# Graph network layer with dense attention on one core: turned blocks, moves and the turn of the mixed values are rescheduled

### What does this kernel compute?

```python
q = jnp.einsum('ni,hio->hno', h, Wq)
k = jnp.einsum('ni,hio->hno', h, Wk)
v = jnp.einsum('ni,hio->hno', h, Wv)
e = leaky_relu(jnp.einsum('hed,hed->he', q[:, src], k[:, dst]), 0.2)
seg_max = segment_max(e, dst)
ex = jnp.exp(e - seg_max[:, dst])
denom = segment_sum(ex, dst)
alpha = ex / jnp.maximum(denom, 1e-09)[:, dst]
out = segment_sum(alpha[..., None] * v[:, src], dst)
```

### What does the change do?

Before, the 25 blocks of a tile are turned as 4, 4, 4 in the last three steps of the next tile and 4, 3, 3, 3 in the first four steps of the one after. Now they are turned as 3, 3, 2 in the last three steps of the next tile and 4, 4, 4, 4, 1 in the first five of the one after. ScalarE moves four blocks of a tile (0, 4, 5, 7) where it moved nine, so VectorE moves 21 where it moved 16. In the first five steps VectorE makes one move between its two log additions. The mixed values are turned in the last step (index 6), where they were turned ahead of the scoring of step 5, and they take a place of their own in the round of the three banks. The products with the values have lists of their own. ScalarE's wait for a free rise buffer becomes one for each half in step 0, and GpSimd takes the halves in the other order in step 5.

```diff
-    VALUES = ((12, 13, 14, 15), (16, 17, 18), (19, 20, 21), (22, 23, 24), (0, 1, 2, 3), (4, 5, 6, 7), (8, 9, 10, 11))
-    LATE = 4
-    BY_ACT = (0, 2, 3, 4, 6, 7, 8, 10, 11)
+    TURNS_OLD = ((8, 9, 10, 11), (12, 13, 14, 15), (16, 17, 18, 19), (20, 21, 22, 23), (24,), (), ())
+    TURNS_NEW = ((), (), (), (), (0, 1, 2), (3, 4, 5), (6, 7))
+    SUMS_OLD = ((3, 4, 5, 6, 7), (8, 9, 10, 11, 12), (13, 14, 15), (16, 17, 18, 19, 20), (21, 22, 23, 24), (), ())
+    SUMS_NEW = ((), (), (), (), (), (0, 1, 2), ())
+    MIX_STEP = LAST
+    MIX_AFTER = 6
+    COPY_STEP = 4
+    SWAPPED = LAST - 1
+    BETWEEN = 5
+    BY_ACT = (0, 4, 5, 7)
...
+        bank_turn = lambda a: a if a <= MIX_AFTER else a + 1
+        before_in_bank = {bank_turn(a): a for a in range(TILES)}
+        mixed = probsT[:, (MIX_AFTER + 1) % 3, 0:D]
...
+        def blocks(old, new, t, u, g):
+
+            return ([(t - 2, u, a) for a in old[g] if has(t - 2)] + [(t - 1, 1 - u, a) for a in new[g] if has(t - 1)])
...
+            def wait_bank(t, place):
+
+                if place == MIX_AFTER + 4:
+                    pe.wait_ge(finished, t + 1)
+                    wait_moved(pe, t, before_in_bank[place - 6])
+                elif place >= 3:
+                    wait_moved(pe, t, before_in_bank[place - 3])
+                elif not (known(t) and t == 0):
+                    wait_moved(pe, t - 1, (23, 24, 22)[place])
...
-                    if g == LATE + 1 and has(t - 2):
-                        turn_mixed(t - 2)
                     if has(t):
                         score_group(t, u, g)
...
+                    turns = blocks(TURNS_OLD, TURNS_NEW, t, u, g)
+                    for of, of_u, a in turns:
+                        if a <= MIX_AFTER or g != MIX_STEP:
+                            turn_probs(of, of_u, a)
+                    if g == MIX_STEP and has(t - 2):
+                        turn_mixed(t - 2)
+                    for of, of_u, a in turns:
+                        if a > MIX_AFTER and g == MIX_STEP:
+                            turn_probs(of, of_u, a)
+                    for of, _, a in blocks(SUMS_OLD, SUMS_NEW, t, u, g):
+                        sum_values(of, a)
...
                 for k in order:
+                    if k == order[1]:
+                        for of, of_u, a in between:
+                            move_probs(of, of_u, a)
...
-                    if g == LATE + 1 and has(t - 2):
+                    mine = [move for move in blocks(TURNS_OLD, TURNS_NEW, t, u, g) if move[2] not in BY_ACT]
+                    between = mine[:1] if has(t) and g < BETWEEN else []
+                    if has(t):
+                        add_logs(t, u, g, between)
+                    for of, of_u, a in mine[len(between):]:
+                        move_probs(of, of_u, a)
+                    if g == MIX_STEP and has(t - 2):
                         finish(t - 2, u)
...
-                    for k, first in enumerate((2, 0)):
-                        if k == 0:
+                    for at_once, (k, first) in enumerate(((0, 2), (1, 0)) if g != SWAPPED else ((1, 0), (0, 2))):
+                        if at_once == 0:
                             pool.wait_ge(risen, t * (2 * GROUPS) + (2 * g + 2))
```

More of the change, by code:

```diff
@@ L1589, in attention @@
         mixedT = values_ps[:, 0:P]
-        mixed = probsT[:, 0, 0:D]
+        bank_turn = lambda a: a if a <= MIX_AFTER else a + 1
+        before_in_bank = {bank_turn(a): a for a in range(TILES)}
+        mixed = probsT[:, (MIX_AFTER + 1) % 3, 0:D]
         key_loaded = [sem(f"key_loaded{u}") for u in range(2)]
@@ L1718, in turn_probs @@
                     pe.wait_ge(exped, t * HEADS + HEADS)
[L1719 to L1725, removed]
+                place = bank_turn(a)
+                wait_bank(t, place)
                 for h in range(HEADS):
-                    ins = nc.tensor.transpose(probsT[:, b, h * P:(h + 1) * P], score[u][h][:, a * P:(a + 1) * P],
+                    ins = nc.tensor.transpose(probsT[:, place % 3, h * P:(h + 1) * P], score[u][h][:, a * P:(a + 1) * P],
                                               ident[0:P, 0:P])
@@ L1732, in sum_values @@
                 wait_moved(pe, t, a)
+                if a == 0 and not (known(t) and t == 0):
+                    pe.wait_ge(mix_copied, t * 1)
                 for h in range(HEADS):
@@ L1739, in turn_mixed @@
                 if has(t + 1):
-                    wait_moved(pe, t + 1, 3)
+                    wait_bank(t + 1, MIX_AFTER + 1)
                 pe.wait_ge(mix_copied, t + 1)
@@ L1767, in raise_group @@
                 act.wait_ge(scored, t * GROUPS + (g + 1))
-                if not (known(t) and t == 0 and g < 2):
-                    act.wait_ge(added, t * (2 * GROUPS) + 2 * (g - 1))
                 n = PW if g < LAST else TAIL
                 for half in range(2):
+                    if not (known(t) and t == 0 and g < 2):
+                        if g == 0:
+                            act.wait_ge(added, t * (2 * GROUPS) + (half - 3))
+                        elif half == 0:
+                            act.wait_ge(added, t * (2 * GROUPS) + 2 * (g - 1))
                     if half == 1:
@@ L1797, in move_probs @@
                 wait_slot(act, t, a)
-                nc.scalar.copy(weighed[:, a % RING].rearrange("p h d -> p (h d)"), probsT[:, a % 3, 0:PW]).then_inc(moved_act, 1)
+                nc.scalar.copy(weighed[:, a % RING].rearrange("p h d -> p (h d)"), probsT[:, bank_turn(a) % 3, 0:PW]).then_inc(moved_act, 1)
             def copy_mixed(t):
@@ L1810, in tile @@
                             steepen(t, u)
[L1811 to L1816, removed]
+                    for of, of_u, a in blocks(TURNS_OLD, TURNS_NEW, t, u, g):
+                        if a in BY_ACT:
+                            move_probs(of, of_u, a)
+                    if g == COPY_STEP and has(t - 2):
                         copy_mixed(t - 2)
@@ L1821, in tile @@
                         keep_positive(t - 1, 1 - u)
-                    for a in mine[1:]:
-                        move_probs(of, of_u, a)
             act.wait_ge(tiny_made, 1)
@@ L1829, in _, with add_logs @@
         def _(dve):
-            def add_logs(t, u, g):
+            def add_logs(t, u, g, between):
                 p, at, w = PIECES[g // 2]
@@ L1863, in move_probs @@
                 wait_slot(dve, t, a)
-                nc.vector.tensor_copy(weighed[:, a % RING].rearrange("p h d -> p (h d)"), probsT[:, a % 3, 0:PW]).then_inc(moved_dve, 1)
+                nc.vector.tensor_copy(weighed[:, a % RING].rearrange("p h d -> p (h d)"), probsT[:, bank_turn(a) % 3, 0:PW]).then_inc(moved_dve, 1)
             def finish(t, u):
@@ L1878, in tile @@
                 for g in range(GROUPS):
-                    if g == LATE + 1 and has(t - 2):
-                        finish(t - 2, u)
[L1881 to L1887, removed]
+                    mine = [move for move in blocks(TURNS_OLD, TURNS_NEW, t, u, g) if move[2] not in BY_ACT]
[3 more added lines that the diff above has]
+                    for of, of_u, a in mine[len(between):]:
+                        move_probs(of, of_u, a)
+                    if g == MIX_STEP and has(t - 2):
+                        finish(t - 2, u)
                     if g == LAST and has(t):
```

### What does the profiler show before the change?

One profiled execution on the slowest core, in us unless ns is written; L12 is line 12 of the kernel. 1 busy time (PEld: TensorE's weight loads), 2 busy tenths in 40 slices (PEclk: granted clock), 3 DMA queues, 4 the chain that ended last, 5 costly groups with the idle time before them and its releaser, 6 DMA issues. The chain is left out here.

```text
span 2789.0 us, 65350 instructions
## 1 busy us (share of the span) xinstructions
PE 2275.2 (82%) x23024; PEld 1658.8 (59%) x23024; DVE 1811.8 (65%) x3137; ACT 1459.7 (52%) x2773; POOL 1889.4 (68%) x1286
## 2 busy tenths in 40 slices
PE   4577777774974888888888888778997999999998
PEld 3466666662432555555656566533544788888887
DVE  8799999994344776777777776411113666666665
ACT  0498989983025888888888887100002333223222
POOL 3487878831506877777787775277775787888884
PEclk7699999996985999999999999899997999999999
DMA  2366767666803111111111112898693332222223
GB/s 52 113 178 189 193 193 196 188 187 186 206 23 88 50 49 49 49 49 49 49 49 49 49 49 16 185 220 189 123 219 72 72 61 59 58 60 56 60 53 60
DMA packets 241964, 285.30 MB, mean 102 GB/s; under 512 B 162714, under 2 KB 180451, under 8 KB 238566
## 3 DMA queue, kind: packets, MB, share of 16 engines
q1 hardware_dynamic: 193035, 248.38, 36.0%
q0 software_dynamic: 48784, 35.00, 6.6%
HBM read 170.23 MB, written 112.10 MB: 101 GB/s over the span
## 5 line engine op out<-in xcount | busy, mean ns | idle before, releaser
L384 POOL DMA_INDIRECT scratch_slots<-sort_pay,sort_slot x440 | 638.8, 1452 | 201.3 <-issue 200.3
L1908 POOL TENSOR_TENSOR score<-score,rise 125x1000 f32<-125x1000 f32 x261 | 559.2, 2162 | 234.3 <-DVE peaks L1850 193.5
L2283 POOL DMA_INDIRECT gathered_rows<-scratch_projected,src_i x385 | 474.0, 1231 | 125.4 <-issue 116.8
L1850 DVE CUSTOM_DVE_ANT_0 score<-raw,log_in 125x1000 f32<-125x1000 f32 (+1 forms) x348 | 330.4, 969 | 177.4 <-PE raw L1707 104.5
L1727 PE MATMUL probsT<-ident,score 125*125 125x125 f32 x2175 | 352.2, 292 | 25.8 <-ACT score L1784 14.8
L1774 ACT ACTIVATE rise<-raw 125x1000 f32<-125x1000 f32 (+1 forms) x350 | 312.7, 918 | 114.0 <-PE raw L1707 75.9
L1727 PEld LDWEIGHTS probsT<-ident,score 125*125 125x125 f32 x2175 | 293.1, 198 | 104.4 <-DVE weighed L1864 56.7
L861 PE MATMUL built<-pair_weight,hot 125*128 125x125 bf16 x3750 | 247.1, 227 | 86.4 <-DVE pair_weight L806 85.1
L861 PEld LDWEIGHTS built<-pair_weight,hot 125*128 125x128 bf16 x3750 | 225.2, 103 | 103.4 <-DVE pair_weight L806 102.1
L1707 PE MATMUL raw<-QT,key 32*125 32x500 f32 x1200 | 182.7, 678 | 93.9 <-DVE peaks L1850 88.4
L1864 DVE COPY weighed<-probsT 125x500 f32<-125x500 f32 x400 | 250.0, 671 | 13.2 <-PE probsT L1727 12.7
(11 more groups left out here) (305 smaller groups left out, 4341.2 us busy)
## 6 DMA issues: line engine op xcount, KB each, us to landing
weights_in<-scratch_weightsT SPq DMA_DIRECT2D x50, 1093.8 KB
scratch_weightsT<-wT SPq DMA_DIRECT2D x25, 1367.2 KB
scratch_logs<-log SPq DMA_DIRECT2D x75, 437.5 KB
log_in<-scratch_logs SPq DMA_DIRECT2D x75, 437.5 KB
counts_in<-scratch_counts SPq DMA_DIRECT2D x25, 683.6 KB
scratch_counts<-cc SPq DMA_DIRECT2D x24, 683.6 KB
scratch_slots<-sort_pay,sort_slot POOLq DMA_INDIRECT x440
weights_in<-scratch_weightsT SPq DMA_DIRECT2D x50, 127.0 KB
```

The source lines that it names most:

```text
L384: nc.gpsimd.indirect_dma_start(rows, bass.IndirectOffsetOnAxis(ap=slot[:, c:c + 1], axis=0), pay[:, c, :], None).then_inc(sort["placed"][u ...
L1850: nc.vector.tensor_tensor_reduce(out=halves(score[u][h]), in0=seen, in1=halves(log_in[:]), scale=1.0, scalar=FLOOR, op0=ALU.add, op1=ALU.m ...
L1908: nc.gpsimd.tensor_tensor(score[u][h][:, here], score[u][h][:, here], rise[:, b, PIECE * (1 - k):PIECE * (2 - k)], ALU.add).then_inc(added, 1)
L2283: nc.gpsimd.indirect_dma_start(gathered[:, g % GATHERS, k, :], None, projected, bass.IndirectOffsetOnAxis(ap=src_i[:, FIRST + g, k:k + 1], ...
```

### What were the times without the change?

| what | us |
|---|---|
| median of three timed runs | 2792.77 (2784.33 to 2798.03) |
| span of the profiled execution | 2789.0 |
| first to last scoring matmul of a full step (L1707) | 848.6 to 1709.5 |
| 1400 to 1450: PE busy | 43.39 of 50 |
| 1400 to 1450: ACT busy | 42.26 of 50 |
| 1400 to 1450: POOL busy | 40.15 of 50 |
| 1400 to 1450: DVE busy | 36.91 of 50 |

### Faster or slower?

The kernel now needs 2.9% less time.

The kernel takes 2710.59 us (2708.35 to 2718.35, four runs) beside 2791.68 us before. The ratio is 0.9713, with a 95% interval of 0.9686 to 0.974: 81 us or 2.9% faster. The span of the profiled execution fell from 2789.0 to 2709.9 us, by 79.1 us. From the first scoring to that of the last tail step it fell from 865.2 to 786.6 us, by 78.6 us, so nearly all of it lies in attention.

What follows compares the result with a forecast made beforehand. It took the order of work in attention as the bound, no engine being full: 3.3 us gained in steps 4 to 6, 1.6 lost in 0 to 3, 1.7 less a tile, times 25 about 42 us; 2751 us, range 2715 to 2793.

Steps and rivals of the forecast that it cites:

- a tile takes 33.82 us: Attention, from a tile's first scoring to the next tile's: 33.82 us before, 18.74 for steps 0 to 3, 15.08 for 4 to 6.
- Steps 0 to 3: First four steps of an attention tile: VectorE's two additions and four moves give 5.0 to 5.2 us a step, losing 1.6 us a tile.
- other side: Three banks bind in steps 0 to 3: next scoring after 5.7 us, costing 4.0 us a tile, 2810 us; slower given 0.12.
- Steps 4 to 6: Last three steps of an attention tile: fall to about 4.5, 4.3 and 3.0 us, 11.8 in all, 3.3 us less.

### Why was the prediction wrong?

The kernel became faster, as forecast, but by 81 us (2791.68 to 2710.59 us) where 42 us was forecast, and the time lies just below the range of 2715 to 2793 us.

**The main cause.** The new order of the work left less on TensorE ahead of the scoring in the three last steps of an attention tile: fewer turns and sums, and no turn of the mixed values that waits for moves. These steps fell from 16.2 us to 11.2 us in the mean, of which 3.9 us is the order of the work and 1.1 us the clock of TensorE; the four first steps gave back 1.6 us. Runs of parts put the 3.4 us a tile together. Ten filler transposes in the kernel before, where TensorE waits for the last exponential in step 4, brought a tile from 34.95 to 33.82 us (2763.5 us). With the mixed turn moved to the last step as well it took 32.90 us (2743.1 us). The rest, above all turns and sums spread to other steps with moves to suit them, makes the last 1.38 us, to 31.52 us. The mixed turn put back in the new kernel cost 1.07 us a tile (2739.05 us), so its share is about 1 us from either side.

**The step that failed: "a tile takes 33.82 us".** The prediction took one tile of the trace as all of them. That tile was at full clock. In ten of 22 tiles the granted clock fell to 0.50 of 2.4 GHz in step 4, while TensorE stood still for 1.24 us for the last exponential, and steps 4 to 6 then took 16.5 to 19.6 us instead of 15.1. The sum had no term for the clock. By the traces it is 25 us; with the wait filled the timed kernel was 32 us faster (ratio 0.9885, 0.9862 to 0.9909). On this the Trainium skill, "TensorE: Matmul & The Clock Gate", section "Loop structure matters more than you think", says that the loop nest decides whether matmuls stay at the fast clock. The trace agrees: with the new order of turns the granted clock is 1.00 in all tiles from the third on, without any filler.

**Steps 0 to 3: the size right, the cause not.** VectorE was to set their pace with four moves and two additions, at 5.0 to 5.2 us a step, and 1.6 us a tile was to be lost. The four took 20.35 us, 1.61 us more than before. But where it waited for nothing VectorE's list took 4.64 us, and at the end of step 1 it stood idle for 0.45 us until the next scoring was there. What makes that step 5.06 us long is a chain through the three PSUM banks that the turns write: the fourth turn waits until VectorE's move between its additions has set a bank free, the sums stand behind that turn on TensorE, and the next scoring stands behind the sums. This is the mechanism that the prediction kept for its other side, so that the size came out is partly luck.

**Steps 4 to 6: too cautious.** The forecast was 4.5, 4.3 and 3.0 us, 11.8 in all. Measured: 5.35, 3.86 and 1.96, 11.17 in all, 0.6 us a tile or 16 us more gain. Step 4 is longer than forecast; its third turn waits 1.00 us for VectorE's move. The last step is shorter because it lost not only turns but all its sums, four blocks or 1.06 us, which had stood ahead of the next tile's scoring. With the 25 us of the clock and these 16 us, the 42 us forecast become 83.

**The other side: the right mechanism, too large.** The prediction held that the fourth turn of a step might wait for a move between the additions, bring steps to 5.7 us and make the kernel slower. It does wait 0.61 us for it in steps 1 and 3, and the chain does end these steps, but after 5.06 us. From scoring to addition, move, turn, sums and the next scoring the starts lie 1.37, 1.12, 0.74, 0.63 and 1.20 us apart. The prediction's terms for the five come to 4.83 us; it added 0.9 us for handoffs where 0.2 us was needed. What would have turned the result is the lack of that move: with all moves behind both additions the kernel took 2928.8 us, 4.9% above before, with falls of the clock in it.

**What the moves do.** With nine moves on ScalarE again the new kernel took 2764.2 us, as step 0 grew by 1.9 us: a bank was then set free by ScalarE only behind both its rises, and the fourth turn waited 1.67 us for it. In this run and in the one with all moves behind both additions the move that frees a bank had gone behind longer work in its engine's list, and more than half of the gain, or all of it, was lost.

What stays open: the runs don't part the spread of the turns from the lists of the sums, nor do they try GpSimd's swapped halves or the finer wait of the rises by themselves. Why the clock fell in ten tiles of before and not in the other twelve, which have the same stop, is not shown.

### What carries over to other kernels?

Before one period of a loop is taken as the unit of a sum, compare the lengths of all periods, and the granted clock beside them. Where a few buffers go round between engines, the place of the freeing operation in its engine's list can count more than the load: taking one move out from between two additions cost 8% here, with the fall of the clock that came with it. A stop of TensorE in an otherwise busy loop may cost more than its own length: where the clock fell, the steps around a stop of 1.24 us became 1.4 to 4.6 us longer.

### What did the runs show of the hardware that was not expected?

A stop of 1.24 us came with a fall of the granted clock from 1.00 to 0.50 that lasted some 10 us or more in five tiles, though TensorE had work without a break for most of it, and less in five others. It came at the same place of the loop but not in each tile: in the profiled execution of before, the long spells began at 1072, 1212, 1352, 1492 and 1632 us, 140 us or four tiles apart, with a short one in the following tile in four of the five; one more short one came at 936 us. With the mixed turn moved, and nothing else, 13 of the 22 tiles had one. In after a stop of 1.31 us, for a move ahead of the fourth turn in step 0 of a tile, came without a fall. Ten transposes, listed as 1.35 us, in the stop of 1.24 us were enough to keep the clock at 1.00 through all tiles from the third on.
